# First group's products tile by tile in front of their biases, with a new order of work on four engines and a new bank plan

### What is the reference?

```python
def linear_attention(x, Wq, bq, Wk, bk, Wv, bv, Wo, bo):   # 16 heads of 8
    Q = elu(x @ Wq + bq) + 1; K = elu(x @ Wk + bk) + 1; V = x @ Wv + bv
    KV = einsum('nshd,nshm->nhmd', K, V); Ksum = K.sum(axis=1)
    Z = 1 / (einsum('nlhd,nhd->nlh', Q, Ksum) + 1e-6)
    return einsum('nlhd,nhmd,nlh->nlhm', Q, KV, Z).reshape(N, L, 128) @ Wo + bo

def attn(x):
    x = layer_norm(x + linear_attention(x, ...), g1, beta1)
    y = relu(x @ W1 + b1) @ W2 + b2                         # 128 -> 512 -> 128
    return layer_norm(x + y, g2, beta2)

def ffn(x):                     # every operand goes through blockwise FP4, blocks of 16
    gate, y = fp4_linear(x, w_gate), fp4_linear(x, w_up)    # 128 -> 352
    return fp4_linear(silu(gate) * y, w_down)               # 352 -> 128

x = x + _layernorm(attn(_layernorm(x)))
x = x + _layernorm(ffn(_layernorm(x)))
```

### What does the change do?

The products of the first group's keys, values and queries now come in front of their biases. The turned rows go to two banks of their own and are copied tile by tile (`first_copy`), and the key and value products wait for one tile each. The bias products close the accumulation. After the warm-up one `stay_busy` product stands between the two turns, where four stood behind them. The loads keep their order. On TensorE, ScalarE, GpSimd and VectorE the operations of all groups are put in a new order, with waits at other places, and nearly all tensors move to other banks. In the last third, the `stay_busy` products are 3 and 24 where they were 8, 9 and 3. The arithmetic on each element is the same but for the place of the bias in the first group's sums.

The diff, cut to its core (the orders on GpSimd and in the rest of the other engines' lists change in the same manner):

```diff
-UT_BANK = (0, 5, 1, 6)
-V_BANK = (2, 2, 0, 6)
-K_BANK = (1, 0, 3, 1)
-Q_BANK = (3, 5, 5, 0)
...
+UT_BANK = (5, 4, 4)
+FIRST_UT_BANK = (0, 1)
+V_BANK = (3, 5, 0, 4)
+K_BANK = (2, 0, 1, 0)
+Q_BANK = (4, 1, 5, 2)
+KV_BANK = (2, 1)
...
         uT_psum, v_psum, k_psum, q_psum, oT_psum, n2T_psum, s_psum, t_psum, vT_psum = (
             [tiles(b) for b in banks] for banks in (
-                UT_BANK, V_BANK, K_BANK, Q_BANK, OT_BANK, N2T_BANK, S_BANK, T_BANK, VT_BANK))
+                (0,) + UT_BANK, V_BANK, K_BANK, Q_BANK, OT_BANK, N2T_BANK, S_BANK, T_BANK, VT_BANK))
+        first_uT_psum = [bank[b][:, 0:P] for b in FIRST_UT_BANK]
         kv_psum = [bank[b][:, 0:D + 1] for b in KV_BANK]
...
+            def first_copy(t):
+                act.wait_ge(first_turned, t + 1)
+                copy(uT[0][:, t, :], first_uT_psum[t]).then_inc(first_uT_ready, 1)
+
             def copy_uT(g):
-                if g == 0:
-                    act.wait_ge(first_turned, GT)
-                else:
-                    act.wait_ge(uT_turned, g)
+                act.wait_ge(uT_turned, g)
                 copy(uT[g], uT_psum[g]).then_inc(uT_ready, 1)
 
...
-            copy_uT(0)
-            exp_k(0)
-            copy_v(0)
+            first_copy(0)
+            first_copy(1)
             exp_q(0)
             copy_uT(1)
+            exp_k(0)
             exp_k(1)
+            copy_v(0)
             copy_v(1)
             copy_uT(2)
...
-            def token_bias(psum, bias):
+            def token_bias(psum, bias, start=True):
                 width = psum.shape[-1]
-                nc.tensor.matmul(psum, picks[:, bias, 0:P],
-                                 bias_parts[:, 0:width].unsqueeze(1).to_broadcast([P, GT, width]),
-                                 start=True, stop=False)
+                return nc.tensor.matmul(psum, picks[:, bias, 0:P],
+                                        bias_parts[:, 0:width].unsqueeze(1).to_broadcast([P, GT, width]),
+                                        start=start, stop=not start)
+
+            def tile_product(psum, t, rhs):
+                return nc.tensor.matmul(psum[:, t, :], uT[0][:, t, :], rhs, start=t == 0, stop=False)
 
...
+            def first_keys(t):
+                if t == 0:
+                    pe.wait_ge(w_attn_loaded, 16)
+                pe.wait_ge(first_uT_ready, t + 1)
+                tile_product(k_psum[0], t, wk)
+
+            def first_values(t):
+                if t == 0:
+                    pe.wait_ge(w_attn_loaded, 16)
+                pe.wait_ge(first_uT_ready, t + 1)
+                tile_product(v_psum[0], t, wv)
+
+            def first_queries(g):
+                pe.wait_ge(w_attn_loaded, 16)
+                pe.wait_ge(first_uT_ready, GT)
+                nc.tensor.matmul(q_psum[0], wq, uT[0], start=True, stop=False)
+
+            def keys_bias(g):
+                biases_ready()
+                token_bias(k_psum[0], BIAS_K, False).then_inc(keys_done, 1)
+
+            def values_bias(g):
+                biases_ready()
+                token_bias(v_psum[0], BIAS_V, False).then_inc(values_done, 1)
+
+            def queries_bias(g):
+                biases_ready()
+                nc.tensor.matmul(q_psum[0], bias_parts[:, 0:D], picks[:, BIAS_Q, :],
+                                 start=False, stop=True).then_inc(queries_done, 1)
+
             def first_turn(t):
                 pe.wait_ge(first_u_ready, t + 1)
-                transpose(uT_psum[0][:, t, :], u[0][:, t, :]).then_inc(first_turned, 1)
+                transpose(first_uT_psum[t], u[0][:, t, :]).then_inc(first_turned, 1)
 
...
             stay_busy(7, WARM_UP)
             pe.wait_ge(consts_built, BUILT)
             first_turn(0)
+            stay_busy(1, 1)
             first_turn(1)
-            stay_busy(1, 4)
-            keys(0)
-            values(0)
-            queries(0)
+            first_keys(0)
+            first_values(0)
+            first_queries(0)
+            first_values(1)
+            queries_bias(0)
+            first_keys(1)
+            values_bias(0)
+            keys_bias(0)
+            turn_u(1)
             set_row_col()
-            turn_u(1)
-            keys_values(0)
             start_r(0)
             keys(1)
+            queries(1)
             values(1)
             turn_u(2)
-            queries(1)
+            keys_values(0)
+            centre_wo()
             keys_values(1)
-            keys(2)
             values(2)
-            centre_wo()
-            attend(0)
             queries(2)
             turn_u(3)
+            attend(0)
+            pe.wait_ge(qT_ready, 2)
+            keys(2)
             pe.wait_ge(wo_ready, 1)
             attend(1)
+            values(3)
...
             hidden(2, 1)
             hidden(2, 0)
+            turn_n2(3)
+            hidden(2, 2)
             variance3(1)
+            hidden(2, 3)
+            start_s(2)
             turn_s(1)
-            hidden(2, 3)
-            hidden(2, 2)
-            turn_w(0)
-            turn_n2(3)
-            start_s(2)
             contract(2, 0)
-            turn_w(1)
             contract(2, 1)
             contract(2, 2)
             contract(2, 3)
+            hidden(3, 1)
+            pe.wait_ge(var_ready[3], 2)
+            turn_w(0)
+            turn_v(0)
+            variance3(2)
+            turn_w(1)
+            turn_s(2)
             hidden(3, 0)
-            hidden(3, 1)
-            variance3(2)
-            turn_v(0)
+            gate(0)
+            hidden(3, 3)
+            pe.wait_ge(var_ready[3], 3)
+            up(0)
             hidden(3, 2)
-            turn_s(2)
-            gate(0)
-            up(0)
-            pe.wait_ge(var_ready[3], 3)
-            hidden(3, 3)
-            gate(1)
-            pe.wait_ge(c4_ready, 3)
             start_s(3)
-            pe.wait_ge(silu_ready, 1)
-            up(1)
             contract(3, 0)
             contract(3, 1)
             contract(3, 2)
+            gate(1)
             contract(3, 3)
+            up(1)
+            variance3(3)
             turn_v(1)
-            variance3(3)
             turn_s(3)
             gate(2)
             up(2)
             gate(3)
+            pe.wait_ge(var_ready[3], 4)
             up(3)
-            pe.wait_ge(var_ready[3], 4)
-            turn_w(2)
-            pe.wait_ge(h_neg_ready, 1)
-            stay_busy(2, 8)
             turn_v(2)
-            turn_h(0)
+            stay_busy(4, 3)
             gate(4)
             up(4)
-            down(0)
-            up(5)
-            turn_h(1)
+            turn_w(2)
             gate(5)
             pe.wait_ge(silu_ready, 5)
-            stay_busy(6, 9)
+            up(5)
+            turn_h(0)
+            pe.wait_ge(wT_ready, 3)
+            stay_busy(2, 24)
             turn_v(3)
-            down(1)
+            down(0)
             gate(6)
+            up(6)
+            gate(7)
             pe.wait_ge(h_neg_ready, 3)
-            up(6)
+            turn_h(1)
+            pe.wait_ge(h_neg_ready, 4)
             up(7)
-            pe.wait_ge(h_neg_ready, 4)
-            gate(7)
             pe.wait_ge(silu_ready, 7)
             turn_h(2)
             pe.wait_ge(silu_ready, 8)
             turn_h(3)
             pe.wait_ge(h_neg_ready, 5)
-            stay_busy(0, 3)
+            down(1)
             turn_h(4)
             down(2)
             down(3)
...
             first_aggregate(0)
+            split_bias(0)
+            first_add_eps(0)
+            split_bias(1)
             first_aggregate(1)
-            first_add_eps(0)
-            split_bias(0)
+            split_bias(2)
             first_add_eps(1)
-            split_bias(1)
-            split_bias(2)
+            split_bias(3)
             first_normalise(0)
-            split_bias(3)
+            statistics1(1)
+            first_normalise(1)
+            aggregate1(1)
             split_bias(4)
-            first_normalise(1)
             split_bias(5)
-            statistics1(1)
             split_bias(6)
-            aggregate1(1)
+            normalise1(1)
             statistics1(2)
-            normalise1(1)
-            feature_k(0)
             aggregate1(2)
             statistics1(3)
             feature_q(0)
+            feature_k(0)
             aggregate1(3)
             normalise1(2)
             feature_k(1)
-            normalise1(3)
-            feature_q(1)
-            mask_kv(0)
             w_max(0)
             w_block_scale(0)
+            w_invert(0)
+            normalise1(3)
+            mask_kv(0)
             w_max(1)
+            feature_q(1)
             invert_den(0)
             divide_o(0)
+            w_block_scale(1)
+            w_invert(1)
+            invert_den(1)
+            divide_o(1)
             feature_k(2)
-            invert_den(1)
-            w_invert(0)
-            divide_o(1)
+            w_max(2)
+            feature_k(3)
+            w_block_scale(2)
             feature_q(2)
```

(193 more changed lines are left out.)

120 lines of the change are left out of this document (53 added, 67 removed).

### Where does the old version spend its time?

The page is one execution under the profiler, slowest core; times in us unless marked ns, Lnnn a source line. Parts: engine busy times, 40 slices in busy tenths (PEclk is TensorE's granted clock), DMA queues, the critical chain, the costliest instruction groups (busy, mean ns, idle before and its releaser), DMA issues.

```text
span 74.1 us, 1492 instructions; the slowest of 8 cores (72.8 to 74.1 us)
## 1 busy us (share of the span) xinstructions
PE 66.4 (90%) x426; PEld 55.3 (75%) x426; DVE 55.2 (75%) x197; ACT 53.4 (72%) x177; POOL 45.5 (61%) x95
## 2 busy tenths in 40 slices
PE   3994799999999999999999999899899899898910
PEld 2762798999998898998998968587658585695900
DVE  3397596799366992034379799999999999999650
ACT  3552266556799989999989699739697954998720
POOL 6691969980563920597642514769169277979850
PEclk9999999999999999999999999999999999999998
DMA  0779970000000000000000000000000000001232
GB/s 0 120 70 283 279 270 7 4 9 0 0 0 0 0 4 0 9 0 0 0 0 0 0 0 0 0 0 0 0 0 9 0 4 0 0 4 35 65 112 71
DMA packets 2624, 2.51 MB, mean 34 GB/s; under 512 B 428, under 2 KB 2360, under 8 KB 2616
## 3 DMA queue, kind: packets, MB, share of 16 engines
q1 hardware_dynamic: 2472, 2.35, 12.5%
q10 hardware_dynamic: 144, 0.07, 0.3%
HBM read 1.89 MB, written 0.52 MB: 33 GB/s over the span
## 4 chain that ended last, share of the span: by engine, by line
PE 39%; DVE 27%; POOL 8%; DMA 7%; ACT 6%; issue 5%; SPq 2%; POOLq 1%; DVEq 0%
DMA w_at<-in_w_attn 7%; PE bank L793 7%; PE bank L905 6%; PE bank L918 5%; DVE silu L1387 4%; PE bank L779 4%; POOL rstd L389 4%; DVE bank L1391 3%; DVE silu L1405 3%; PE bank L868 3%; ACT junk L507 2%; PE bank L858 2%; DVE h_y L1410 2%; PE bank L850 2%; POOL hq L430 2%
## 5 line engine op out<-in xcount | busy, mean ns | idle before, releaser
L389 POOL TENSOR_TENSOR rstd<-var_eps,minus_half 128x2 f32<-128x2 f32 x16 | 11.8, 744 | 17.6 <-ACT junk L507 14.7
L425 POOL TENSOR_TENSOR h_y<-silu,h_inv 128x352 f32<-128x352 f32 x8 | 6.7, 832 | 4.0 <-DVE h_inv L1401 4.0
L905 PE MATMUL bank<-x1T,w_ff 128*128 128x256 f32 x32 | 9.0, 382 | 0.0
L1008 PE MATMUL bank<-ones 128*128 128x256 bf16 x44 | 7.5, 334 | 1.2 <-DVE ones L1428 1.2
L918 PE MATMUL bank<-hidT,w_centred 128*128 128x256 f32 x32 | 7.7, 379 | 0.0
L1008 PEld LDWEIGHTS bank<-ones 128*128 128x128 bf16 x44 | 5.2, 121 | 2.9 <-DVE ones L1428 1.2
L568 ACT ACTIVATE hidT<-bank,col 128x256 f32<-128x256 f32 x16 | 7.1, 490 | 0.0
L918 PEld LDWEIGHTS bank<-hidT,w_centred 128*128 128x128 f32 x32 | 5.8, 190 | 0.8
L983 PE MATMUL bank<-wdT,hT 128*128 128x129 f32 (+1 forms) x48 | 6.4, 278 | 0.0
L962 PE MATMUL bank<-wgT,vT 128*128 128x352 f32 x16 | 6.2, 470 | 0.1
L983 PEld LDWEIGHTS bank<-wdT,hT 128*128 128x128 f32 (+1 forms) x48 | 5.8, 190 | 0.4
(11 more groups left out here) (161 smaller groups left out, 193.1 us busy)
## 6 DMA issues: line engine op xcount, KB each, us to landing
w_rows<-in_w_fp SPq DMA_DIRECT2D x1, 560.0 KB, 6.1
w_ff<-in_w_ffn SPq DMA_DIRECT2D x1, 512.0 KB, 6.7
out_y<-y_out SPq DMA_DIRECT2D x8, 64.0 KB, 1.6
x_in<-in_x SPq DMA_DIRECT2D x3, 128.0 KB, 5.3
w_at<-in_w_attn SPq DMA_DIRECT2D x1, 192.0 KB, 5.5
x_in<-in_x ACTq DMA_DIRECT2D x1, 64.0 KB, 2.6
x_in<-in_x SPq DMA_DIRECT2D x1, 64.0 KB, 2.4
w_at<-in_w_attn SPq DMA_DIRECT2D x1, 64.0 KB, 5.9
```

The costliest lines, as they stand in the source:

```text
L389: pool.tensor_tensor(of_group(rstd[n], g), of_group(var_eps[n], g), minus_half[:, :], ALU.pow).then_inc(rstd_ready[n], 1)
L425: pool.tensor_tensor(blocks(h_y[k]), blocks(h[k]), spread(h_inv[k], HB), ALU.mult).then_inc(h_y_ready, 1)
L905: nc.tensor.matmul(hid_psum[g][c], w_ff[:, c * P:(c + 1) * P], x1T[g], start=True, stop=True).then_inc(hid_done[c], 1)
L1008: nc.tensor.matmul(bank[b][:, 0:GN], ones3[:, 0:P], ones3[:, :], start=True, stop=True)
```

### How fast was the old version?

| | before |
|---|---|
| median of 3 runs | 75.16 us (74.97 to 76.38) |
| the profiled execution, its own time | 75.79 us |
| its span on the slowest core (core 1) | 74.1 us |
| spans of all cores | 72.8 to 74.1 us |
| granted TensorE clock, by core | 0.991 to 1.000 |
| TensorE (PE) busy | 66.4 us (90%) |
| VectorE (DVE) busy | 55.2 us (75%) |
| ScalarE (ACT) busy | 53.4 us (72%) |
| GpSimd (POOL) busy | 45.5 us (61%) |

### What happened to the run time?

Faster: a run takes 0.57% less time than it did.

The new kernel takes 74.99 us (median of 20 runs, 74.57 to 76.90), the kernel before on the same chip 75.27 us (median of 20). The ratio is 0.9943, 95% interval 0.9920 to 0.9965, so the change is worth 0.43 us: clear of the noise, and well within 2%. The ratio leaves out the slower executions, 7 of the new kernel's 20 (76.26 to 76.90 us, with single cores 1.5 us and more longer) and 1 of the old kernel's (76.38 us), so that the two medians lie only 0.28 us apart. In the profiled executions the slowest core's span is 73.0 us after and 74.1 us before; those are two single executions, so the 1.1 us between them is not the effect.

The account below looks back on a forecast made before the run. TensorE was taken as full to 35 us and VectorE as busy 19.74 of 20 us from 45 to 65 us. Start 0, variance shifts nearly cancelling, 0.3 us net won: 75.16 - 0.3, about 74.8 us, range 73.6 to 76.2 us.

Parts of the forecast that it names:

- earlier weight work on VectorE: VectorE's weight work coming earlier in the new order, expected to give 0.3 us net once the variance shifts nearly cancel.
- The first group's part has nothing to win: term 0: Start of the dense stage: the landing of `w_at` releases TensorE's first product, so the start stays near 7.9 us.
- The second group's variance comes 0.65 us later, the third's 0.54 us earlier; these nearly cancel: TensorE's new order: second group's variance product behind a turn and a hidden product, 0.65 us later; third group's 0.54 us earlier.
- The work of both engines is unchanged, so only idle time of VectorE ahead of 45 us can be won: TensorE and VectorE keep their work; only VectorE's idle time is winnable, 6.5 us of it in 20 to 35 us.
- The 27 filler products of the last third, 20 before, fall into TensorE's slack: Last third on TensorE: fillers grow from 20 to 27, 0.13 us each, 0.9 us in all, hidden in its slack.

### Why was the prediction right, and which of its steps were not?

The kernel was forecast to become 0.3 us faster (75.16 - 0.3 = 74.86, written as 74.8 us), with 73.6 to 76.2 us as range and no change over 2% as the likeliest case. It became 0.43 us faster. The total is right, but by luck: the 0.3 us was put down to earlier weight work on VectorE with no row or sum behind it, and of the four steps that were argued, one held and three did not.

**The main cause** is two gains of about the same size. First, TensorE's first product starts 0.00 to 0.05 us behind the landing of the weights, where it started 0.23 to 0.27 us behind it. Second, the new order takes 0.2 us less from that product to the last output: VectorE's last stretch, from the first gate product to the last scale-up, fell by 1.10 us (24.84 to 23.74 us on every core), and the way to its start grew by 0.8 us and the tail behind it by 0.09 us. Landing to last output fell from 64.29 to 64.46 us to 63.91 to 63.95 us, which has the size of the measured change. With the new order alone, without the new form, the kernel took 75.14 us where the one before took 75.21 us; with the new form alone 75.29 us against 75.26 us; only both together gave the 0.43 us. The new bank plan, the orders of ScalarE and GpSimd and the fillers of the last third were never changed alone, so their share in the second gain is not shown. That the stretch sets the end was shown by lengthening it alone: with a dozen dependent instructions of VectorE put next to each other it grew by 3.06 us, and so did the way to the last output, on cores at the full clock. Of the 0.8 us by which the way to its start grew, 0.20 us are work moved there out of the stretch; VectorE starts the second group's `v_scale_down(1)` 35.61 us behind the first product where it started it at 34.01 us, and what part of the other 0.6 us is due to which wait was not isolated.

**"The first group's part has nothing to win: term 0".** Wrong, by 0.2 us and more. The first product (at 7.94 us a bias product, and not a key product as the forecast read its row) is indeed released by the weights, before and after. But the old form lost 0.25 us between the landing and the product, and the new form loses almost nothing; in the kernel with only the new form, and in the one with only the new order, the two values are found again (0.02 to 0.09 us and 0.27 us). Why the old form needs 0.25 us (a bias product comes first, behind a row of waits) was not isolated. The form also frees the start from the biases, which the new order finishes up to 1 us later than the old one. With the form undone in the new order the kernel took 0.9981 of the time before instead of 0.9943. Put alone into the old order the form gave nothing (0.9994): on two of eight cores TensorE then waited 0.25 and 0.45 us for the columns' load in front of the second group's turn. The new order puts that turn first, but the columns can still hold it up: on its slowest core TensorE waited 0.24 us for them.

**"The second group's variance comes 0.65 us later, the third's 0.54 us earlier; these nearly cancel".** The signs are right, but such counting along TensorE's list is no price. Counted from the first product VectorE reads the second variance 0.75 us later and the third 0.96 us earlier. The second is not late because of the two pieces in front of it: ScalarE ended the square that the variance product sums 0.66 us later (27.48 us behind the first product where it was 26.82 us):

```profile
33.12 0.47 ACT L576 ACTIVATE q_exp<-bank,row_col 128x256 f32<-128x256 f32 x1
```

```profile
33.80 0.48 ACT L579 ACTIVATE q_exp<-bank,row_col 128x256 f32<-128x256 f32 x1
```

The first line is from core 4 of the kernel before (first product at 6.77 us), the second from core 1 of the new one (6.80 us). With the variance put back in front of the two pieces TensorE waited 0.31 us for this square, ScalarE waited 0.98 us for the turn, the third group's variance came 1.4 us later, and the kernel took 76.42 us. The third group's gain is what lets `residual1(2)`, the third group's residual sum, run ahead of `gated(0)` with no wait; in the kernel before, put one place forward, it waited 0.25 us for its root and started no earlier behind `gated(0)`.

**"The work of both engines is unchanged, so only idle time of VectorE ahead of 45 us can be won".** This is the step that failed by its logic. (Its rows begin at 20 us, so they do not show that TensorE is full from 7.9 us on.) VectorE's idle time in 20 to 35 us was not won back, it grew (6.5 to 8.1 us). What shrank is the time in which the trace calls it busy, 24.47 to 23.43 us in the last stretch, for nearly the same instructions. The 1.10 us, by starts of successive instructions, are 0.20 us of work moved out (`residual1(2)`, 0.53 us, went ahead of the stretch and a rounding, 0.33 us, came into it); 0.53 us in three instructions with two SBUF inputs that no longer run, or run less, into a GpSimd product; and about 0.4 us net of gaps behind dependent instructions and of waits. These three parts are read from the two traces; no run shortened the stretch alone, and the one that tried, by closing two gaps in the kernel before, lengthened it to 25.54 us. The largest of the three instructions, in the kernel before and in the new one:

```profile
55.81 0.79 POOL L430 TENSOR_TENSOR hq<-h_y,h_scale 128x352 f32<-128x352 f32 x1
...
56.24 0.64 DVE L1364 SCALAR_TENSOR_TENSOR v_y<-c,v_invr 128x256 f32<-128x256 f32 x1
```

```profile
55.14 0.35 DVE L1396 SCALAR_TENSOR_TENSOR v_y<-c,v_invr 128x256 f32<-128x256 f32 x1
```

Before, it ends 0.28 us behind GpSimd's product (56.60 to 56.88 us). After, it starts 0.15 us behind the end of one (54.20 + 0.79 us) and ahead of the next, at 55.37 us. The Trainium skill, in "SBUF — State Buffer", section "SBUF: two separate sides", says that VectorE and GpSimd take a shared pair of SBUF ports by an exclusive lock, held for the whole instruction, also against a VectorE instruction with two SBUF inputs. The trace agrees: the instruction that started during GpSimd's product ended only behind it, by 0.28 us.

**"The 27 filler products of the last third, 20 before, fall into TensorE's slack".** Held for the block of 24, read from the trace: the last group's turn, which stands behind it, started at 58.16 us, and the rows for that turn were ready at 58.10 us.

The errors offset each other. The start was under-counted by 0.2 us; the 0.3 us put down to earlier weight work stood near the 0.2 us that the new order gave, and those were won in the last stretch.

### What carries over to other kernels?

Busy time is not a constant of the work: read the starts of successive instructions on the engine that is full, and look at every one that is longer, or starts later, than its like elsewhere. Such time is won by what stands between two dependent instructions and by when GpSimd works, not by removing work. An order is one piece over all engines: three sets of local moves cost 0.7 to 3.1 us, since another engine's work arrived just in time for the old place, or the moved instructions came to stand behind a neighbour or a GpSimd product that held them. And when a release by a load is the start of everything, compare the landing with the first instruction behind it, not only its place among the waits.

### What did the runs show of the hardware?

A VectorE instruction over 256 columns with two SBUF inputs that starts while GpSimd runs a product over 352 columns ends 0.28 to 0.29 us after GpSimd's end, on all cores of all nine traces of this case (the long ones took 0.57, 0.59, 0.64, 0.89 and 1.02 us where 0.35 to 0.42 us is usual). It counts as busy while it is held. One over 16 columns (0.29 us where 0.17 us is usual) ended 0.03 us behind GpSimd's end. If VectorE's instruction started first, its length was the usual one, and GpSimd's product took 0.81 to 0.97 us in place of 0.78 to 0.79 us. While GpSimd computed a root over 2 columns (0.69 us and more), VectorE's instructions kept their 0.41 to 0.44 us.

A VectorE instruction that reads the result of the one in front of it starts 0.03 to 0.04 us after that one's end; one that does not starts 0.08 to 0.09 us before that end. That is about 0.12 us for each such pair. Behind `v_small`, for example, `v_scale`, which reads it, starts 0.21 us later, and `h_inv`, which does not, 0.09 us later (the kernel before, core 1):

```profile
37.30 0.18 DVE L1346 SCALAR_TENSOR_TENSOR v_small<-v_amax,rstd 128x16 f32<-128x16 f32 x1
37.51 0.17 DVE L1351 TENSOR_SCALAR v_scale<-v_small 128x16 f32<-128x16 f32 x1
...
47.75 0.17 DVE L1346 SCALAR_TENSOR_TENSOR v_small<-v_amax,rstd 128x16 f32<-128x16 f32 x1
47.84 0.28 DVE L1401 RECIPROCAL h_inv<-h_scale 128x22 f32<-128x22 f32 x1
```

The Trainium skill, in "VectorE: DVE Perf Modes", section "The DRAIN you can't avoid", reports that eight `tensor_copy` in a chain took the same time with a semaphore after each as with one behind the last, and says that there the semaphore costs nothing extra. Here an instruction that waits for its neighbour comes 0.12 us later than one that does not; the measurement decides, for instructions of this size.

The same idle time of TensorE lowered the granted clock on some cores and not on others. In the kernel with VectorE's dependent instructions put together TensorE waited 2.43 to 2.44 us for GpSimd's `hq` on every core (here core 0, then core 1):

```profile
58.61 0.52 PE L783 MATMUL bank<-ident,hq 128*128 128x128 f32 x3 [2.44 <-POOL hq L432]
...
57.92 0.87 PE L783 MATMUL bank<-ident,hq 128*128 128x128 f32 x3 [2.44 <-POOL hq L432]
```

On five cores the clock stayed at 1.00 (2.4 GHz). On cores 1, 4 and 7 it fell to the lower level, 1.2 GHz, within 1 us of the wait's end, and rose again: on core 1 the granted clock was 1.00 in 50 to 55 us, 0.63 in 57 to 59 us, 0.52 in 59 to 61 us and 1.00 in 61 to 63 us. VectorE's last stretch was 28.3 to 28.5 us on these three cores against 26.8 us on the others.
